# Routed rows that carry the centred token and its inverse root instead of the normalised token

### What is the reference?

```python
h = tok(x, W)                                   # patches, real DFT, projection to 64 features
h = h + attn(_layernorm(h), ...)                # keys, gradients of a two-layer memory, one AdamW step, retrieval
h = h + ffn(_layernorm(h), ...)

def _layernorm(x, axis=-1, eps=1e-05):
    m = jnp.mean(x, axis=axis, keepdims=True)
    v = jnp.var(x, axis=axis, keepdims=True)
    return (x - m) / jnp.sqrt(v + eps)

def ffn(x, gate_w, gate_b, w1, w2, w3):
    probs = softmax(x @ gate_w + gate_b)        # 16 experts
    top_probs, top_idx = top_k(probs, 2)
    top_probs = top_probs / sum(top_probs)
    hidden = silu(x @ w1[e]) * (x @ w2[e])      # for each expert e, 64 -> 128
    return sum over the two picked e of top_prob[e] * (hidden @ w3[e])
```

### What does the change do?

Rows now hold the centred token, not multiplied by the inverse root, and one more word with the root itself. The expert pass multiplies by the root as the scale of SiLU, which takes a scale per partition and so one activation per tile, four per group in place of one; for the second factor the root is multiplied into the weight. The two products with the root over 128x512 in the routing stage go. The inverse root takes one third-order and one Newton step (9 links) in place of three Newton steps (11 links), in the first stage and in the routing stage. In ScalarE's order of the routing stage, the two SiLUs of the next turn stand ahead of the first square, and the copies of the high part stand ahead of those of the sum. The waits for a free row buffer move to the first writer.

```diff
@@ -31,7 +31,8 @@
 
 
 NTOK = B * TOK
-HI, LO, ACC, WT, SLOT, NEXT, ID, ROW = 0, D, 2 * D, 3 * D, 3 * D + PICKS, 3 * D + PICKS + 1, 3 * D + 2 * PICKS, 3 * D + 2 * PICKS + 1
+HI, LO, ACC, WT, ROOT = 0, D, 2 * D, 3 * D, 3 * D + PICKS
+SLOT, NEXT, ID, ROW = ROOT + 1, ROOT + 2, ROOT + 1 + PICKS, ROOT + 2 + PICKS
 REGION = NTOK + 128
 REGIONS = PICKS * NE
 PAD_ROW = NE * REGION
@@ -145,14 +146,18 @@
 
     link(dve.tensor_scalar(y.bitcast(U32), v.bitcast(U32), 1, None, ALU.logical_shift_right))
     link(dve.tensor_scalar(y.bitcast(U32), y.bitcast(U32), -1.0, RSQRT_GUESS, ALU.mult, ALU.add))
-    for _ in range(3):
-        link(dve.scalar_tensor_tensor(t, y, -0.5, y, ALU.mult, ALU.mult))
-        link(dve.tensor_tensor(t, t, v, ALU.mult))
-        link(dve.scalar_tensor_tensor(y, t, 1.5, y, ALU.add, ALU.mult))
+    link(dve.tensor_tensor(t, y, y, ALU.mult))
+    link(dve.tensor_tensor(t, t, v, ALU.mult))
+    link(dve.scalar_tensor_tensor(t, t, -10.0 / 3.0, t, ALU.add, ALU.mult))
+    link(dve.scalar_tensor_tensor(y, t, 5.0, y, ALU.add, ALU.mult))
+    link(dve.scalar_tensor_tensor(t, y, -0.5 / ROOT_OF, y, ALU.mult, ALU.mult))
+    link(dve.tensor_tensor(t, t, v, ALU.mult))
+    link(dve.scalar_tensor_tensor(y, t, 1.5, y, ALU.add, ALU.mult))
     assert k[0] == ROOT_STEPS
 
 
-ROOT_STEPS = 11
+ROOT_STEPS = 9
+ROOT_OF = 64.0 / 9.0
 RSQRT_GUESS = float(0x5f3759df)
 
 
@@ -395,7 +400,7 @@
                         dve.wait_ge(s["sq"], n[c])
                         dve.tensor_reduce(vsum[:, c, :], tiles(sq[:, c, :]), AX.X, ALU.add).then_inc(s["vs"], 1)
                     dve.wait_ge(s["vs"], n[1])
-                    dve.tensor_scalar(var[:, :, :], vsum[:, :, :], 1.0 / D, EPS_LN, ALU.mult, ALU.add).then_inc(s["var"], 1)
+                    dve.tensor_scalar(var[:, :, :], vsum[:, :, :], ROOT_OF / D, ROOT_OF * EPS_LN, ALU.mult, ALU.add).then_inc(s["var"], 1)
                     dve.wait_ge(s["var"], one)
                     inverse_root(dve, var[:, :, :], std[:, :, :], rstd[:, :, :], s["rstd"], it * ROOT_STEPS)
                     for c in range(2):
@@ -612,8 +617,8 @@
         cnt = sb("cnt", [128, REGIONS], BF16, at=a)
         bx, s0, s1, xt, sq, x2 = (two(n) for n in "bx bs0 bs1 bxt bsq bx2".split())
         rows = [sb(f"rows{r}", [128, NT2, ROW], at=a) for r in range(2)]
-        msum, vsum, var, std, rstd, m1, m2, dm, th, km = (sb(n, [128, NT2], at=a) for n in
-                                                          "bm bv bvar bstd brstd bm1 bm2 bdm bth bkm".split())
+        msum, vsum, var, std, rstd, hroot, m1, m2, dm, th, km = (sb(n, [128, NT2], at=a) for n in
+                                                          "bm bv bvar bstd brstd bhroot bm1 bm2 bdm bth bkm".split())
         L, ge = (sb(n, [128, NT2 * NE], at=a) for n in "bL bge".split())
         OH, SC, SL = (sb(n, [128, REGIONS * NT2], at=a) for n in "bOH bSC bSL".split())
         base = sb("bbase", [128, REGIONS], at=a)
@@ -721,27 +726,28 @@
                         act.copy(x2[:, c, :], XB[c][:, :]).then_inc(s["x2T"], 1)
 
                     def high(c):
-                        act.wait_ge(s["v"], it * K + (1 + AT["x2"][c]))
+                        act.wait_ge(free[r], two_turns + 1)
+                        act.wait_ge(s["v"], it * K + (1 + AT["xc"][c]))
                         act.copy(rows[r][:, c * NT:(c + 1) * NT, HI:HI + D].bitcast(F32R), xt[:, c, :].rearrange("p (t f) -> p t f", f=D)
                                  ).then_inc(s["hi"], 1)
 
                     if more:
                         for c in range(2):
                             fetch(it + 1, c, it * 2 + (c + 1))
-                    square(0)
                     if more:
                         silu("s0", s0, XB, "z0", 0, it + 1, 0)
                         silu("s0", s0, XB, "z0", 0, it + 1, 1)
+                    square(0)
                     square(1)
                     transposed(0)
                     transposed(1)
+                    high(0)
+                    high(1)
                     keep(0)
                     keep(1)
                     if more:
                         silu("s1", s1, ZB, "z1", 1, it + 1, 0)
                         silu("s1", s1, ZB, "z1", 1, it + 1, 1)
-                    high(0)
-                    high(1)
                     act.wait_ge(w_in, 16 * 2 * G)
                     act.copy(w12h[:, bass.ds(it * 2, 2), :], w12[:, bass.ds(it * 2, 2), :]).then_inc(s["w_hi"], 1)
                     act.wait_ge(s["v"], it * K + (1 + AT["dm"][0]))
@@ -851,12 +857,12 @@
                             dve.wait_ge(s["sq"], it * 2 + (c + 1))
                             step("vsum", c, dve.tensor_reduce(half(vsum, c), tiles(sq[:, c, :]), AX.X, ALU.add))
                         after("vsum", 1)
-                        step("var", 0, dve.tensor_scalar(var[:, :], vsum[:, :], 1.0 / D, EPS_LN, ALU.mult, ALU.add))
+                        step("var", 0, dve.tensor_scalar(var[:, :], vsum[:, :], ROOT_OF / D, ROOT_OF * EPS_LN, ALU.mult, ALU.add))
                         after("var")
                         inverse_root(dve, var[:, :], std[:, :], rstd[:, :], s["rstd"], it * ROOT_STEPS)
-                        for c in range(2):
-                            dve.wait_ge(s["Tx"], it * 2 + (c + 1))
-                            step("x2", c, dve.tensor_tensor(tiles(xt[:, c, :]), tiles(xt[:, c, :]), bc(half(rstd, c)), ALU.mult))
+                        dve.wait_ge(free[r], two_turns + 1)
+                        step("root", 0, dve.tensor_copy(row[:, :, ROOT], rstd[:, :]))
+                        step("hroot", 0, dve.tensor_scalar(hroot[:, :], rstd[:, :], 0.5, None, ALU.mult))
 
                     def low():
                         for c in range(2):
@@ -899,8 +905,9 @@
                         after("id")
                         step("ids", 0, dve.tensor_scalar(ids[:, :], ids[:, :], float(G * TOK), None, ALU.add))
                         dve.wait_ge(s["th"], one)
-                        step("wt1", 0, dve.tensor_scalar(row[:, :, WT], th[:, :], 0.5, 0.5, ALU.mult, ALU.add))
-                        step("wt2", 0, dve.tensor_scalar(row[:, :, WT + 1], th[:, :], -0.5, 0.5, ALU.mult, ALU.add))
+                        step("wt1", 0, dve.scalar_tensor_tensor(row[:, :, WT], th[:, :], 1.0, hroot[:, :], ALU.add, ALU.mult))
+                        after("wt1")
+                        step("wt2", 0, dve.tensor_tensor(row[:, :, WT + 1], rstd[:, :], row[:, :, WT], ALU.subtract))
 
                     def slots():
                         dve.wait_ge(s["RK"], one)
@@ -922,7 +929,6 @@
                     normalise()
                     picks()
                     count()
-                    dve.wait_ge(free[r], two_turns + 1)
                     low()
                     label()
                     slots()
@@ -1071,7 +1077,7 @@
                     pe.matmul(XB[k][0:1, 0:NTILES], place[:, k:k + 1], LIVE[:, :], start=True, stop=True).then_inc(tp, 1)
 
 
-_STEPS = [("msum", 0), ("xc", 0), ("msum", 1), ("xc", 1), ("vsum", 0), ("vsum", 1), ("var", 0), ("x2", 0), ("x2", 1)]
+_STEPS = [("msum", 0), ("xc", 0), ("msum", 1), ("xc", 1), ("vsum", 0), ("vsum", 1), ("var", 0), ("root", 0), ("hroot", 0)]
 _STEPS += [(name, 0) for name in "Lr L p0m p0ge p0key p0km p0oh L2 p1m p1ge p1key p1km p1oh scan dm cnt".split()]
 _STEPS += [("lo", 0), ("lo", 1)]
 _STEPS += [(name, 0) for name in "id ids wt1 wt2 base carry sl pick slotf".split()]
@@ -1191,7 +1197,10 @@
                         k = nxt.j % 2
                         nxt.done(act, "H")
                         nxt.back(2).done(act, "hid")
-                        act.activation(gl[:, k, :].rearrange("p (t h) -> p t h", h=HID), HP[k][:, :, 0:HID], ACT.Silu).then_inc(s["gl"], 1)
+                        for t in range(GT):
+                            last = act.activation(gl[:, k, t * HID:(t + 1) * HID], HP[k][:, t, 0:HID], ACT.Silu,
+                                                  scale=xt[nxt.j][:, t, ROOT:ROOT + 1])
+                        last.then_inc(s["gl"], 1)
                     nxt = at.back(-2)
                     if nxt.exists():
                         nxt.done(act, "T1")
```

### Where does the old version spend its time?

One profiled execution on the slowest core, in us unless ns is written; L12 is line 12 of the kernel. 1 busy time (PEld: TensorE's weight loads), 2 busy tenths in 40 slices (PEclk: granted clock), 3 DMA queues, 4 the chain that ended last, 5 costly groups with the idle time before them and its releaser, 6 DMA issues. The chain is left out here.

```text
span 965.7 us, 15322 instructions
## 1 busy us (share of the span) xinstructions
PE 701.9 (73%) x4034; PEld 456.0 (47%) x4035; DVE 453.9 (47%) x1014; ACT 321.0 (33%) x563; POOL 470.1 (49%) x467
## 2 busy tenths in 40 slices
PE   3799999999997597778763076766774577777760
PEld 3224434424434365555542065655663466666650
DVE  1246745745756548898888142322322133232320
ACT  0134444444435243333332033333331233333320
POOL 2020221121122004777767537777777277777774
PEclk9999999999999799898985589999987699888985
DMA  9995965956900291222222255555452334333320
GB/s 185 195 167 99 172 117 103 187 106 115 178 0 1 49 204 42 71 71 75 71 71 71 71 141 158 151 156 158 145 148 77 102 93 107 97 103 106 94 73 5
DMA packets 118113, 104.63 MB, mean 108 GB/s; under 512 B 27470, under 2 KB 111893, under 8 KB 118088
## 3 DMA queue, kind: packets, MB, share of 16 engines
q1 hardware_dynamic: 99400, 74.10, 37.5%
q0 software_dynamic: 17888, 30.06, 9.2%
q10 hardware_dynamic: 800, 0.16, 0.1%
HBM read 70.81 MB, written 35.58 MB: 110 GB/s over the span
## 5 line engine op out<-in xcount | busy, mean ns | idle before, releaser
L691 POOL DMA_INDIRECT routed_rows<-rows x128 | 129.0, 1008 | 89.7 <-issue 81.2
L1176 POOL DMA_INDIRECT out_dram<-cx x144 | 143.6, 997 | 59.3 <-issue 41.5
L1172 POOL DMA_INDIRECT routed_rows<-cx x144 | 142.3, 988 | 61.8 <-issue 40.2
L1274 PE MATMUL ct<-cst,cx 128*128 128x128 f32 x288 | 50.6, 302 | 128.1 <-DMA cx<-routed_rows 128.0
L452 PE MATMUL tok<-xb,M 128*64 128x512 f32 x512 | 131.1, 622 | 12.6 <-DMA xb<-in_x_dram 12.6
L272 POOL TENSOR_TENSOR x<-keys,s 128x512 f32<-128x512 f32 x16 | 25.8, 1614 | 219.5 <-ACT q L332 219.5
L1222 DVE TENSOR_TENSOR chid<-cgl,ch 128x512 f32<-128x512 f32 x72 | 49.5, 687 | 132.3 <-ACT cgl L1194 132.3
L1247 PE MATMUL cyp<-w3s,chT 128*128 x576 | 96.1, 318 | 9.9 <-issue 6.0
L1274 PEld LDWEIGHTS ct<-cst,cx 128*128 128x128 f32 x288 | 32.8, 148 | 141.0 <-DMA cx<-routed_rows 140.9
L1214 DVE TENSOR_TENSOR cwy<-cyp,cx 128x256 f32<-128x256 f32 x72 | 30.5, 424 | 136.9 <-PE cyp L1247 133.2
L1247 PEld LDWEIGHTS cyp<-w3s,chT 128*128 128x128 f32 x576 | 81.5, 218 | 25.2 <-issue 24.8
(11 more groups left out here) (200 smaller groups left out, 1147.0 us busy)
## 6 DMA issues: line engine op xcount, KB each, us to landing
cx<-routed_rows SPq DMA_DIRECT2D x288, 98.5 KB
xb<-in_x_dram SPq DMA_DIRECT2D x32, 576.0 KB, 9.6
xb<-in_x_dram SPq DMA_DIRECT2D x32, 512.0 KB, 7.9
routed_rows<-pad SPq DMA_DIRECT2D x2, 1674.5 KB, 17.8
routed_rows<-cx POOLq DMA_INDIRECT x144, 2.6
out_dram<-cx POOLq DMA_INDIRECT x144, 2.2
xb<-in_x_dram SPq DMA_DIRECT2D x32, 64.0 KB, 7.6
w<-in_L_ffn_w_dram SPq DMA_DIRECT2D x4, 512.0 KB, 9.9
```

Of the source, the lines that this page charges most:

```text
L691: pool.indirect_dma_start(out=xs[0], out_offset=bass.IndirectOffsetOnAxis(ap=rows[r][:, t, SLOT:SLOT + 1].bitcast(U32), axis=0), in_=rows[ ...
L1172: pool.indirect_dma_start(out=xs[1], out_offset=bass.IndirectOffsetOnAxis(ap=xt[j][:, t, NEXT:NEXT + 1].bitcast(U32), axis=0), in_=xt[j][: ...
L1176: pool.indirect_dma_start(out=out_rows, out_offset=bass.IndirectOffsetOnAxis(ap=xt[j][:, t, ID:ID + 1].bitcast(U32), axis=0), in_=xt[j][:, ...
L1274: mm = pe.transpose(T1B[:, t * 128:(t + 1) * 128], xt[nxt.j][:, t, 0:2 * D], ident)
```

### How long did it take before?

| | |
|---|---|
| time, median of 3 runs | 967.79 us (965.61 to 969.36) |
| profiled execution | 967.6 us, span 965.7 us |
| TensorE matmul / VectorE / ScalarE / GpSimd busy | 73% / 47% / 33% / 49% of the span |
| TensorE busy in 140 to 310 us | 159.56 of 170 us |
| VectorE busy in 350 to 505 us | 133.95 of 155 us |
| GpSimd busy in 350 to 505 us | 97.15 of 155 us |
| one link of the inverse root (128x16) | 0.17 us, 0.21 us from start to start |
| transposes of one turn (L1007, 8 of 128x128) | 1.94 us |
| activation of a group of an expert pass (L1194, 128x512) | 0.597 us mean, 72 times |

### What was expected?

Each stage had its own limit: routing the logits chain and GpSimd's scatters, the first stage a busy TensorE, the passes TensorE's waits for rows. 967.8 - 8 - 1 + 2 was given as about 960.5 us, range 953 to 968.

### Did it help?

New time over old: 0.9978, so close to no change.

The changed kernel takes 965.86 us (median of 20 runs, 962.52 to 969.74) against 968.61 us (median of 20, 965.61 to 970.76): ratio 0.9978, 95% interval 0.9968 to 0.9988. It is faster by 2.75 us, where about 7 were forecast.

A forecast was written before the change was run, and what follows sets the result against it.

The forecast's parts named there:

- The waits named for these two stages: Routing: VectorE waits 1.59 us for logits, GpSimd about 15 us for VectorE; passes: TensorE waits 128 us for rows, 2.1 for hidden tile.
- the rival named for the other side: Expert passes: four activations cost 0.6 us over slack in a third of 72 groups, routing scatter-bound; about 975 us; slower 0.09.
- VectorE's shorter work only becomes waiting: Routing turn: VectorE loses 1.29 and 0.42 us, gains about 0.35; most becomes a longer wait for the logits.
- The order moves the logits by about 0.8 us a turn: Routing stage: two SiLUs moved into ScalarE's idle time let the first half transpose about 0.8 us earlier.
- Eight turns of that, some more in the last: Routing stage: 0.8 to 1.1 us for each of eight turns, more in the last, which lacks z1 products: 8 us.
- The cap: Routing stage: 127 scatter steps at 0.969 + 0.30 us need 161 of 176 us, so at most about 15 us can go.
- 1 us in the first stage: First stage, TensorE busy 94% from 140 to 310 us: two root links of 0.21 us less per turn save 1 us.
- 2 us for the four SiLUs: Expert passes: four activations add some 0.4 us per group, nearly all hidden behind TensorE's waits for rows; 2 us charged.
- the estimate in the forecast: Expert passes: one activation of 0.60 us becoming four with a scale each adds some 0.4 us per group.

### Why the prediction had the direction right and the size wrong

Forecast were 8 us less in the routing stage, 1 less in the first stage and 2 more in the expert passes, about 960.5 us; 965.86 was measured, inside the range given, but with 2.75 us gained in place of 7.3. The waits named for these two stages were there, but both terms were mis-sized: the routing stage gave about 5.4 us in place of 8, and the four SiLUs cost 3.9 in place of 2. Two sums do not come out as written: 967.8 - 8 - 1 + 2 is 960.8, and 0.6 us in a third of 72 groups is 14.4 us, so the rival named for the other side comes to about 982 us, not 975.

**The main cause.** Two effects work against each other. ScalarE's new order in the routing stage (two SiLUs of the next turn ahead of the first square), alone in the kernel before, gave 963.49 us against 968.89 (ratio 0.9946, 0.9929 to 0.9963), 5.4 us by the medians. The four SiLUs per group, alone in the kernel before, cost 3.9 us (972.76 us, ratio 1.0047, 1.0028 to 1.0065); in the changed kernel they cost 3.0, as it took 962.85 us (0.9941) with one SiLU put back. All else in the change moved no time that these runs resolve: the changed kernel with one SiLU and the old kernel with the new order overlap in their intervals.

**VectorE's shorter work only becomes waiting: right.** Two multiplications (1.29 us) and two links of the root were taken out of a turn. The wait for the logits grew from 6.7 to 11.2 us over the stage, and to 16.7 us when the old order was put back, and that kernel was slower than the one before (971.40 us, ratio 1.0029).

**The order moves the logits by about 0.8 us a turn: right.** The transposes of the first half waited for two SiLUs that stood behind the first square, as they reuse the PSUM banks those read. With the SiLUs ahead of it they begin 0.02 us after that square, not 1.35, and TensorE's products between the transposes and the logits begin 2.25 us after it, not 3.08. A turn went from 22.07 to 21.13 us, and to 21.14 us by the order alone; the trace of another kernel whose routing stage is that of before shows 21.74, so the runs' medians, not single traces, carry the size.

**Eight turns of that, some more in the last, 8 us "under the cap" of 15: this is the step that failed, in the count of the turns and in the cap.** Six turns gained. From the first centring of the second turn to that of the eighth, VectorE took 134.1 us before and 127.6 after, 6.5 less; 5.0 of it is 0.83 us of order in each of six turns, and TensorE's products ahead of the logits, whose length goes with the granted clock, took 17.4 us there against 19.3. The last turn gained nothing: no SiLUs of a next turn stand in its way, its transposes began 0.02 us after the first square before as well, and from its first centring to its last cast it took 20.2 us before and 20.0 after.

The cap was worked out with the median scatter, 0.969 us. But the 127 scatters ahead of the last took 128.0 us (1.008 in the mean) and the gaps between them 47.9, so that, at 0.30 us a gap and one of 1.9 that stays, only 7.6 us could go, not 15. They went, but the scatters grew by 2.2 us in sum (1.025 in the mean), and the stretch from the first to the last shrank by 5.3 us, from 175.9 to 170.6. GpSimd then waited for nothing. VectorE did deliver the last turn 8.0 us sooner (525.6 to 517.6 us), but the last scatter started only 6.8 us sooner (548.3 to 541.5), 1.5 of it from an earlier first scatter.

**1 us in the first stage: not shown.** With nine links of the root the routing stage's first centring starts at 346.6, 346.9 and 350.2 us in the traces of three kernels, with eleven at 347.8, 348.1 and 350.8. The spread is larger than the term.

**2 us for the four SiLUs: mis-sized, 3.9 measured alone.** That the longer activation hides holds for the steady part: from first to last scatter the two passes take 369.6, 371.2 and 371.7 us with four SiLUs and 370.7, 371.0 and 371.0 with one. The traces show why: GpSimd's scatters lie back to back there, with no gap over 0.33 us in any of the six kernels run, so its pace sets these stretches. What the forecast left out is the start of each pass, where nothing is in flight and the SiLU is on the chain from the first transposes to the first scatter. The two starts together take 39.1, 39.6 and 39.1 us with four and 35.9, 36.6 and 36.4 with one: 3.0 us more, most of the cost. One activation adds 1.14 - 0.60 = 0.54 us, and two groups stand behind each other before the first scatter, as VectorE multiplies the second group's hidden tile before it weights the first group's result. TensorE's clock adds to this in some starts. The first transposes to the first scatter of pass 1, before and in the changed kernel (us, busy time of PE, PEld, DVE, ACT, POOL with counts, granted clock, DMA share, GB/s):

```profile
557.10:567.50 10.40, 9.08 (x54) 7.81 (x55) 2.60 (x5) 4.02 (x7) 0.02 (x1) 0.74 0.58 152
550.20:561.40 11.20, 8.81 (x52) 7.50 (x53) 2.62 (x5) 4.99 (x13) 0.00 (x1) 0.79 0.60 159
```

The start of pass 2 in the changed kernel, in stretches:

```profile
752.30:757.00 4.70, 3.95 (x16) 3.25 (x16) 0.00 (x0) 1.30 (x4) 0.00 (x0) 0.50 0.55 146
757.00:761.00 4.00, 2.90 (x14) 2.80 (x14) 0.69 (x1) 1.48 (x4) 0.00 (x0) 0.50 0.52 137
761.00:763.20 2.20, 2.20 (x13) 2.20 (x12) 0.69 (x1) 1.61 (x5) 0.00 (x0) 0.51 0.68 174
763.20:767.00 3.80, 3.34 (x28) 3.02 (x28) 1.83 (x4) 2.20 (x6) 1.46 (x2) 1.00 0.40 105
```

and in the kernel before:

```profile
758.50:762.00 3.50, 2.74 (x11) 2.34 (x12) 0.00 (x0) 0.58 (x1) 0.00 (x0) 0.50 0.69 175
762.00:763.30 1.30, 1.30 (x7) 0.90 (x5) 0.19 (x1) 0.60 (x1) 0.00 (x0) 0.50 0.58 151
763.30:765.00 1.70, 1.14 (x8) 0.98 (x9) 0.50 (x1) 1.02 (x2) 0.00 (x0) 0.81 0.69 185
765.00:769.00 4.00, 4.00 (x33) 3.59 (x32) 1.53 (x3) 1.87 (x5) 0.03 (x1) 1.00 0.62 156
```

In pass 1 the start takes 0.8 us more at a clock that is no lower, so that much goes with the activations. In pass 2, 12.9 us against 10.5, the clock differs. TensorE had waited over 21 us for rows and starts at 0.50, the lower of its two levels, 1.2 GHz. Before, it left that level within 6.5 us of the start of the pass; in the changed kernel it stayed there for 10.9 us, with a 1.1 us wait for the hidden tile between. That the longer activation brought this about is not shown: with one SiLU put back the granted clock of this start was also low (0.65 against 0.74 of before), and it took 11.2 us.

The size of an activation could have been had closer. By the Trainium skill's page "ScalarE: Activation LUTs", section "What ACT_TABLE_LOAD costs", an activation costs 186 ns and 0.833 ns per element, each pointer operand 93 ns more, and neighbours overlap by 93 ns. From that an estimate is 386 + 3 x 293 = 1265 ns for four of 128 with a scale per partition, against 613 ns for one of 512: 0.65 us more. The traces show 1.14 against 0.60, so 0.54; the estimate in the forecast was 0.4.

### What carries over to other kernels?

A cap drawn from an engine's pace needs the mean step, not the median, and the gaps that the profile shows are closer still: 15 us of room were expected here, and the gaps held 7.6. A gain per turn counts only in the turns that have the wait, six of eight here. When a pipeline hides a longer step in its steady part, still count that step for each group on the chain at each start, and see from the trace at which clock TensorE runs there (0.50 here, after waits of over 21 us). And when one engine waits for another, look first at what order lets the other start: moving two instructions into idle time gave more alone (963.49 us) than the whole change with it (965.86 us).

### What did the runs show of the hardware that was not expected?

Some small VectorE instructions of the routing stage end only when a GpSimd scatter ends. The cast that ends a turn and the first small tensor_scalar operations behind the squares took 0.17 to 0.21 us or, in some turns, 0.22 to 0.41. In the traces of all six kernels each of the longer ones began 0.53 to 0.73 us into a scatter and ended within 0.03 us of that scatter's end: in the changed kernel, the first link of the root from 438.14 us for 0.40 beside a scatter from 437.60 for 0.97. In the first stage, which has no scatters, the same link never took more than 0.177 us. By the Trainium skill's page "SBUF — State Buffer", section "Who interferes with whom", VectorE's casts and tensor_scalar operations can take a port pair that GpSimd shares, and the one that comes second waits for the whole instruction of the other. The common end of the longer ones and the scatters agrees with that; that it is these ports stays an inference.

The scatters were longer too where the engines kept the same pace: 1.024 to 1.026 us in the mean in the three traces with the new order, 1.008 to 1.020 in the three with the old. What lengthens them is not shown.
